# Leaving out four bunches of idle transposes in a two-layer transformer kernel

**Profiler page.** How to read it: one execution, slowest core, us unless ns; L and a number is a source line. 1 busy time by engine, 2 the same in 40 slices (tenths; PEclk the granted TensorE clock), 3 DMA queues, 4 the chain that set the end, 5 groups by cost and what they waited for, 6 DMA issues and landing times.

```text
span 577.5 us, 9972 instructions
## 1 busy us (share of the span) xinstructions
PE 530.5 (92%) x3332; PEld 404.9 (70%) x3332; DVE 363.0 (63%) x963; ACT 302.4 (52%) x561; POOL 206.1 (36%) x241
## 2 busy tenths in 40 slices
PE   6879999999998788999999998889999997878995
PEld 6857756566444667888888887876777764567885
DVE  5487778777763866555454558477777778482114
ACT  4226778777876263333333442257777775425431
POOL 5043333432331115545545573013332334205443
PEclk9788999999999999999999999789999999889998
DMA  8200000000010000111111010000000000000002
GB/s 274 69 20 0 2 1 0 2 1 1 29 36 28 28 1 28 55 56 41 41 54 54 27 56 27 1 1 2 2 1 2 1 2 2 0 2 27 28 1 73
DMA packets 7096, 15.57 MB, mean 27 GB/s; under 512 B 1296, under 2 KB 2832, under 8 KB 7056
## 3 DMA queue, kind: packets, MB, share of 16 engines
q1 hardware_dynamic: 7056, 15.05, 8.2%
HBM read 14.00 MB, written 1.05 MB: 26 GB/s over the span
## 4 chain that ended last, share of the span: by engine, by line
PE 79%; DVE 11%; ACT 3%; issue 3%; POOL 0%; DVEq 0%
PE psum L284 14%; PE psum L286 14%; PE psum L285 14%; PE psum L371 12%; PE psum L397 9%; PE psum L383 9%; PE psum L356 5%; DVE maxes L701 1%; PE psum L460 1%; PE psum L292 1%; DVE xT_lo L619 1%; ACT xT_hi L981 1%; DVE normed L610 1%; DVE masked_scores L709 1%; ACT probsT L1031 1%
## 5 line engine op out<-in xcount | busy, mean ns | idle before, releaser
L1031 ACT ACTIVATE probsT<-psum 128x512 f32<-128x512 f32 (+3 forms) x256 | 127.5, 520 | 61.5 <-PE psum L383 59.5
L371 PE MATMUL psum<-kT,qT 128*128 128x512 f32 (+3 forms) x256 | 107.8, 425 | 5.9 <-DVE maxes L709 2.1
L701 DVE TENSOR_REDUCE maxes<-psum 128x1 f32<-128x512 f32 x128 | 85.6, 686 | 31.4 <-PE psum L371 29.7
L1244 POOL TENSOR_TENSOR h_lo<-probsT,h_hi 128x512 fp32r<-128x512 f32 x46 | 59.4, 1292 | 126.1 <-ACT h_hi L1096 126.1
L383 PE MATMUL psum<-qT,kT 128*128 128x512 f32 (+3 forms) x256 | 96.1, 387 | 2.6 <-ACT probsT L1031 2.3
L371 PEld LDWEIGHTS psum<-kT,qT 128*128 128x128 f32 x256 | 49.5, 194 | 45.8 <-DVE maxes L701 26.9
L284 PE MATMUL psum<-xT_hi,we_hi 128*128 128x512 f32 x184 | 73.7, 401 | 3.6 <-ACT xT_hi L981 3.2
L709 DVE CUSTOM_DVE_ANT_0 masked_scores<-psum,causal_mask 128x128 f32<-128x128 f32 (+3 forms) x128 | 60.7, 488 | 25.1 <-PE psum L371 23.8
L285 PE MATMUL psum<-xT_lo,we_hi 128*128 128x512 f32 x184 | 73.4, 399 | 0.0
L286 PE MATMUL psum<-xT_hi,we_lo 128*128 128x512 f32 x184 | 73.3, 399 | 0.0
L383 PEld LDWEIGHTS psum<-qT,kT 128*128 128x128 f32 x256 | 48.9, 193 | 23.5 <-ACT probsT L1031 10.5
(11 more groups left out here) (142 smaller groups left out, 995.7 us busy)
## 6 DMA issues: line engine op xcount, KB each, us to landing
stage_w<-in_stream_w SPq DMA_DIRECT2D x23, 384.0 KB, 3.0
stage_qkv<-in_wqkv SPq DMA_DIRECT2D x2, 768.0 KB, 6.0
resid<-in_x SPq DMA_DIRECT2D x2, 512.0 KB, 5.5
out<-resid SPq DMA_DIRECT2D x8, 128.0 KB, 2.0
b_qkv<-in_bqkv SPq DMA_DIRECT2D x2, 384.0 KB, 5.5
stage_wo<-in_wo SPq DMA_DIRECT2D x2, 256.0 KB, 5.6
b_o<-in_bo SPq DMA_DIRECT2D x2, 128.0 KB, 5.7
rope_tables<-in_rope SPq DMA_DIRECT2D x1, 256.0 KB, 8.7
```

What stands on the lines that cost most here:

```text
L371: mm = pe.matmul(PS[:, bank, 0:keys], QT[s1][:, h // 2, qt * P:(qt + 1) * P], KT[s1][:, h, 0:keys], start=True, stop=True)
L701: dve.tensor_reduce(MX[s1][:, h, qt:qt + 1], PS[:, BANK_S1[u % 2], 0:keys], AX.X, ALU.max).then_inc(s1_reduced, 1)
L1031: act.activation(PT[:, u % NRING, q0:SEQ], PS[:, BANK_S2[u % 2], q0:SEQ], ACT.Exp, scale=SCALE).then_inc(exp_done, 1)
L1244: pool.tensor_tensor(H[1][:, :], HF[half], H[0][:, :].bitcast(F32), ALU.subtract).then_inc(h_lo, 1)
```

**Starting point.**

| | before |
|---|---|
| median of the runs | 580.07 us |
| the profiled execution's own time | 579.26 us |
| its span in the trace | 577.5 us |
| mean granted TensorE clock | 0.962 |
| TensorE matmul busy (PE) | 530.5 us (92%), 3332 instructions |
| VectorE busy (DVE) | 363.0 us (63%) |
| ScalarE busy (ACT) | 302.4 us (52%) |
| GpSimd busy (POOL) | 206.1 us (36%) |
| chain that ended last | PE 79%, DVE 11%, ACT 3%, issue 3% |

**Reference program.**

```python
x = x + _L0_attn_ref(_layernorm(x), Wq, bq, Wk, bk, Wv, bv, Wo, bo)    # 16 heads of 16
x = x + _L0_ffn_ref(_layernorm(x), gate_weight, expert_bias, gate_proj, up_proj, down_proj, ...)
x = x + _L1_attn_ref(_layernorm(x), w_qkv, b_qkv, w_proj, b_proj)      # causal
x = x + _L1_ffn_ref(_layernorm(x), gate_w, up_w, down_w, gate_s, up_s, down_s)
```

**Modification.** The helper `keep_warm`, its four calls and its two constants are taken out. Nothing else is touched, and the values that are computed are the same.

```diff
-BANK_WARM = 0
-WARM_UP = (14, 11, 9, 6)
...
-                    if c == -2 and u == 5:
-                        keep_warm(WARM_UP[2 * layer + 1])
...
-            def keep_warm(n):
-
-                with pe.Fori(0, n):
-                    for _ in range(4):
-                        pe.transpose(PS[:, BANK_WARM, 0:P], ident[:, :], ident[:, :])
-
...
             pe.wait_ge(ident_loaded, 16)
-            keep_warm(WARM_UP[0])
             for layer in range(2):
                 norm_to_features(2 * layer, 0)
...
                     for half in range(2):
                         down(0, EXPERTS, half)
-                    keep_warm(WARM_UP[2])
```

**After the run.** The edit cost 0.88% of the run time.

| | before | all four bunches out |
|---|---|---|
| median of the runs | 579.65 us (579.07 to 580.86, 4 runs) | 585.47 us (583.03 to 587.64, 4 runs) |
| ratio | | 1.0088, 95% interval 1.0059 to 1.0118 |
| span of the profiled execution | 577.5 us | 583.9 us |

The kernel without the bunches is slower by 0.88%, which is 5.1 us, with an interval of 3.4 to 6.8 us (the ratios times 579.65).

The account below looks back on a forecast made before the run. TensorE's lower clock behind the gaps was to cost +0.4, +1.5, +1, +0.6 and +1.5 less 0.3, together about +4.5 us, a little vanishing where VectorE paces the attention: 584 us, range 580 to 588.5.

Parts of the forecast that it names:

- The mechanism and the sign: Work behind the gaps left by the bunches starts at TensorE's lower clock; slower by over 0.3%, chance 0.68.
- the bunches hold nothing up: After three of four bunches TensorE still waits 0.39 to 0.58 us; only the fourth delays work, at most some 0.3 us.
- the start would lose some 2.9 us: Layer 0's opening: +0.4 behind the first bunch, +1.5 behind the second, +1 for the projections from 30 us on.
- Behind the first bunch the forecast charged 0.4 us: Layer 0: eight transposes go from 1.09 to about 2.2 us, mostly hidden by VectorE's weight split: +0.4.
- a wait of some two us: TensorE between stages: gaps of two to four us already cost clock, in spite of the bunches.
- Behind the second bunch the forecast charged 1.5 us: Layer 0: two turns of 0.53 us and eight transposes lie on the path to the second half's features: +1.5.
- For the projections behind the features it charged 1 us: Layer 0, from 30 us on: projections lose the fast microsecond or so they still had: +1.
- layer 1 would lose about 0.6 us behind the third bunch: Layer 1's opening: +0.6, as half of the transposes overlap with the evictions.
- the fourth bunch's 1.2 us: Layer 1's first attention step: as behind the second, less a shorter gap, +1.5, less 0.3 saved delay.
- the rival with 579.5 us: The clock falls at these places anyway and VectorE's softmax chain swallows the rest; within 0.3% was given 0.26.

**Why the prediction was right, and where its terms were off.**

The main cause: without the idle transposes TensorE goes into its next real work at the lower of its two clock levels, 1.2 GHz, in the two places where a layer begins, and part of that work lies on the path that sets the end. Eight transposes that took 1.09 us take 1.94 to 1.97 us at both openings. The granted clock behind them was 0.50 from 359 to 373 us, where before it had been 0.52 and then, from 366 us, 0.99; at the start only the pace shows it. Over eight profiles of kernels with different bunches left out, the start of layer 0 took 2.3 us more on average without its two bunches, and the opening of layer 1 took 3.8 us more without its two than where the bunch ahead of it stands, together 6.1 us; measured were 5.1 us (0.88%, interval 3.4 to 6.8). Leaving out the first two bunches alone cost 0.47% (0.24 to 0.71), the last two alone 0.80% (0.53 to 1.08), so neither place is the whole cause. The Trainium skill, "TensorE: Matmul & The Clock Gate", section "What's actually happening", says that "the default state is throttled, and activity releases the throttle"; the runs here agree, for with no bunch the first transposes that the core runs take 1.94 us instead of 1.09.

The forecast was 584 us, within 580 to 588.5, and 585.47 was measured. Its terms add up to 4.7 us, which it gives as about 4.5. The mechanism and the sign held; most of the terms were off, some up and some down, so that the total came out so near is in part luck. Point by point:

- That the bunches hold nothing up, since TensorE waits behind them anyway: it held. With the bunch out, the turn of the query stack at 26 us still waited for the same instruction of VectorE, now for 5.69 us instead of 0.39.
- That the start would lose some 2.9 us: the mean of the profiles gives 2.3 us, but not where the forecast put them. Behind the first bunch the forecast charged 0.4 us, for eight transposes. Up to VectorE's write of the first key stack, where only the first bunch can act, the start took 18.1 us on average with the first two bunches (16.8 to 19.3) and 19.5 without: 1.5 us, since the projection behind the transposes is also faster in some executions. In the first profile of the kernel before it was not, as the clock had fallen to 0.50 from 15 to 21 us despite the bunch, and the pair of profiles that the change came with shows a loss of only 0.9 us for the whole start. In two other profiles with the first two bunches in place that projection kept its clock, behind a wait of the same 2.05 us, and the start took 40.5 us instead of 42.8; so a wait of some two us does not always cost the clock, as the forecast took it to.
- Behind the second bunch the forecast charged 1.5 us, for turns and transposes on the path to the second half's features: that way took 4.5 us without the bunch and 4.1 with it, in every profile, so 0.4 us. The transposes do not lie on that path. ScalarE is still copying the turned keys (1.2 us with and without the bunch) and goes on to the features without a wait. For the projections behind the features it charged 1 us: the means differ by 0.4 us (19.2 and 19.6), less than the spread among profiles with the bunches (17.8 to 19.6).
- That layer 1 would lose about 0.6 us behind the third bunch and 1.2 behind the fourth: the first of these is the step that clearly failed, in its size. With the third alone left out the opening took 34.3 us, 2.1 more than the mean of 32.2 with it, and the kernel was 0.71% (0.47 to 0.95) slower. I charged the missing third bunch with the opening transposes only, because in the profile at hand the projection behind them ran at a mean clock of 0.52 even with the bunch. That projection took 5.4 us there and in all four profiles without the third bunch, but 4.5 us in the three other profiles with it. So the bunch also speeds up the projection, in three of four profiles, and the one profile had hidden it. Up to the key stack the opening took 10.2 us in those three, 11.1 in the one and 11.8 in all four without the bunch.
- Of the fourth bunch's 1.2 us, 0.3 lie where the forecast put them: the way from the key stack to the second half's features took 4.1 to 4.2 us with it and 4.5 without. With the fourth alone left out the opening took 31.9 us, no more than the mean of 32.2, and the kernel was 1.0024 times the time before (0.9985 to 1.0062): this can't tell 1.2 us from nothing. For layer 1 behind those features the forecast had no term, though it had one for layer 0. With both of the last bunches gone that part took 19.7 us on average, against 17.5 where the third stands: 2.2 of the 3.8 us. The granted clock from 376 to 383 us was 0.53 with all four out and 0.98 before.
- That the clock falls at these places anyway and VectorE swallows the rest, the rival with 579.5 us: the first half was so in one profile, the second was not.

What the forecast didn't foresee is the spread of the rest. In the pair of profiles of the change, the 40 us of the router stage lost 3.1 us, as much as the opening of layer 1. Three kernels that left out only bunches that come after that stage took 39.7, 42.4 and 42.5 us in it, and two profiles of the kernel before 38.3 and 39.7, all with the same instructions up to there; so a difference of that size comes without the change, with the way the clock fell in an execution. That the first two bunches have some part in it is neither shown nor excluded: the means are 40.5 us with them (five profiles) and 41.7 without (three). The Trainium skill says in the same section of "TensorE: Matmul & The Clock Gate" that the gate's timing is free-running and is not reset when a kernel starts; that fits these differences between executions, but no run here set that timing on purpose, so as a cause of them it is only argued.

Open: the loss with the third bunch alone out (4.1 us by the ratio, interval 2.7 to 5.5) is larger than the 2.1 us that its one profile shows in the opening; where the remainder of its runs' loss lay can't be seen from one profile. The two halves left out one at a time cost 0.47% and 0.80%, together more than the 0.88% and 0.94% of the two measurements with all four out; the intervals overlap. Neither the first nor the second bunch was left out by itself, so what each is worth in the time of a run isn't measured.

**What to carry to other kernels.**

Work on an engine that otherwise waits can be worth its place: before a stretch where TensorE is on the path, idle transposes that end before the data arrive held nothing up, and the four bunches together were worth 0.9% here. Not each bunch need pay: leaving out the third alone, which stands ahead of the projection that opens layer 1, cost 0.71%, while a loss without the fourth could not be told from none. Slow work costs only where the next engine waits for it: eight transposes that took 0.9 us longer delayed the features by 0.4 us at most, as ScalarE was busy with other copies. And before a difference between two profiles is put down to a change, look whether it lies where the change acts: half of the lag between the two profiles here lay in a stage that varied by 4 us with the same instructions.

**What the hardware showed that was not expected.**

The clock at the places between the stages is not the same from execution to execution. In five of the eight profiles the instructions up to the end of the router stage were those of the kernel before, and that stage took 38.3, 39.7, 39.7, 42.5 and 42.4 us.

The mean granted clock on the page can be too good at the start. In the kernel with all four out these stretches were reported:

```profile
11.00:20.00 9.00, 7.24 (x32) 6.77 (x32) 3.86 (x5) 2.09 (x5) 0.25 (x1) 1.00 0.69 248
20.00:30.00 10.00, 3.52 (x18) 2.90 (x17) 7.08 (x20) 3.40 (x6) 0.52 (x1) 1.00 0.00 0
```

Yet its matmuls of 192 columns there ran at the pace of the lower level, as two neighbours in the timeline at 16 us and two at 35 us show:

```profile
16.07 0.41 PE L282 MATMUL psum<-wqkv_hi,xT_hi 128*128 128x192 f32 x1
16.29 0.41 PE L283 MATMUL psum<-wqkv_lo,xT_hi 128*128 128x192 f32 x1
...
34.86 0.28 PE L283 MATMUL psum<-wqkv_lo,xT_hi 128*128 128x192 f32 x1
34.97 0.28 PE L284 MATMUL psum<-wqkv_hi,xT_lo 128*128 128x192 f32 x1
```

They start 0.22 us apart at 16 us and 0.11 us apart at 35 us, at the same reading of 1.00. So the reading of 1.00 at the start is not to be trusted here, and the mean of 0.950 for the kernel without bunches, against 0.962 before, understates what was lost; the pace of equal matmuls shows it.
